# A decoder kernel's routing in four choice groups, turned token rows copied in their own slot, and the inverse of the softmax sums one slot earlier

## The chip, the cores and the metric

The kernel runs on one core of one Trainium2 chip. The metric is device time in microseconds (us). The engines are TensorE (PE; PEld is its weight load), VectorE (DVE), ScalarE (ACT), GpSimd (POOL) and SyncE (SP), which issues most of the DMAs.

## The reference

Two decoder layers work on a tensor X of 8 batches x 256 tokens x 256 features. What matters here is layer 0's second and third part and the same second part of layer 1:

```python
x = x + self_attention(layernorm(x))            # layer 0: window of 64
x = x + cross_attention(layernorm(x), ctx)      # 16 heads of depth 16
xf = layernorm(x)                               # token rows for the router
probs = softmax(xf @ router_w)                  # 8 experts
top_vals, top_idx = top_k(probs, 2)             # two experts for each token
# each expert takes its first 256 tokens for either choice, in token order
y[token] += weight * expert(xf[token])          # 256 -> 1024 -> gelu -> 256
```

Layer 1 has a neural-memory block in place of self-attention, then a cross-attention and another mixture of experts with a router of its own. A token's place at its expert is the count of earlier tokens that chose the same expert, so batches have to be placed in order, with a running count carried from one group of batches to the next.

## The kernel before, in words

The attention of layer 0 is one stream of 16 batches, 8 of self-attention (g = 0 to 7) and 8 of cross-attention (g = 8 to 15). Layer 1's cross-attention is a second stream of 8 (g = 16 to 23). Each batch has 16 heads, and a head is a slot: every engine's program is written out by a loop over slots s, and in each slot it emits whatever is due there. `due(first, s, offset)` gives the batch for which slot s lies `offset` slots behind the batch's first. So an offset is a place in the order of one engine, not a time. Below, z is s - 128, counted from the first cross-attention batch, so that batch b of the cross-attention begins at z = 16 b.

In a slot TensorE computes the scores of the head ten slots ahead (L1076), and the scores transposed of the head itself (L1092, L1095). ScalarE takes their exponential (L1359), GpSimd adds its two halves (L894), VectorE takes the row maximum of the head ten ahead (L710 in cross-attention of layer 0, L707 in layer 1), and every four heads TensorE multiplies by the values (L1145) and sums (L1150, `attend`). The row maxima of four heads go through VectorE (L720, L722), TensorE (L1129), ScalarE (L1350) and a DMA (L1352) into the queries. Once 8 heads are done, VectorE inverts the sums and multiplies (`normalise_heads`, L728 and L731, once for f = 0 and once for f = 1); with both, TensorE projects out (`project_out`, L1166), and VectorE adds the residual (L737) and takes the statistics (L306). `group_root` (L678, 14 small instructions) makes the reciprocal root of the variance.

Beside the cross-attention the token rows of finished batches go to the router: ScalarE normalises the rows (L410), TensorE turns them (`row_transposes`, L422), ScalarE copies the turned rows out of PSUM (`keep_rows_transposed`, L429), TensorE multiplies by the router (`router_logits`, L437) and VectorE copies the logits (L443). In the first stream these are at slots 44, 47, 48, 49 and 50 behind the batch's first for batches 0 to 5; in the second for batches 0 to 3.

The choice of experts is made in groups of batches, `CHOICE`. For each group VectorE chooses (`choose`, five parts, with an exponential of ScalarE at L482), TensorE counts earlier tokens (`count_choice`, L489 and L490), and VectorE copies the counts (`copy_counts`) and places (`place`, three parts, ends in the row numbers at L525 and the weights at L527). GpSimd then scatters the token rows with one indirect DMA per 128 tokens and choice (`scatter`, L541), 32 in all. The experts' first load waits for all 32 (`experts_sync`), and TensorE starts the experts behind it.

An engine works strictly in its own order; semaphores order the engines against each other. TensorE may hold two heads of scores before it waits for their row maximum, and two before it waits for exponentials.

## Time and profile before

| what | value |
|---|---|
| median of 3 timed runs | 1806.16 us (1804.14 to 1809.3) |
| the profiled execution | 1808.8 us, its span 1807.1 us |
| busy in the span | PE 1598.5, DVE 982.1, ACT 694.7, POOL 552.8 us |
| mean granted clock of TensorE | 0.947 |

The span divides into the first attention stream (to about 510 us), the end of routing (to 549), layer 0's experts (to about 790), the memory block (to about 1410), the second attention stream (to about 1670) and the last experts. A row of the timeline gives the start, the duration, the engine, the line and operation, and in brackets how long the engine had stood idle before it and what ended that. A clock of 1.00 is 2.4 GHz, of 0.50 is 1.2 GHz; a window's figure is the mean over the window.

### The profile page before, as it was taken

The numbers are of one execution on the slowest core, as the hardware profiler recorded it, in microseconds if no ns is written. First come the engines' busy times: TensorE is split into PE (matmuls) and PEld (weight loads), VectorE is DVE, ScalarE is ACT, GpSimd is POOL, SyncE is SP. The second block draws the span as 40 slices with busy tenths as digits, with TensorE's granted clock in tenths as the row PEclk, the third lists the DMA queues.
The fourth block names the chain that finished last, engine by engine and source line by source line (L and its number), as shares of the span: only waits on it lengthen the run. The fifth ranks groups of instructions, "written<-read, shape, count | busy, mean of one in ns | idle before, by whom it ended". The sixth has DMA issues, their size and how long they took to land.

```text
span 1807.1 us, 31231 instructions
## 1 busy us (share of the span) xinstructions
PE 1598.5 (88%) x10381; PEld 1220.8 (68%) x10413; DVE 982.1 (54%) x3297; ACT 694.7 (38%) x1677; POOL 552.8 (31%) x782
## 2 busy tenths in 40 slices
PE   4898999989738999959999999999997688888999
PEld 3666665555425666648889899899886455555887
DVE  6888788776741000126534444344453478778464
ACT  2555555454311211203334343343342355554422
POOL 3666555444371011121111120120100356553100
PEclk8999999998868999979999999999998799999999
DMA  7433432222122332340000000000000333120000
GB/s 162 125 102 99 120 100 64 63 54 60 48 79 92 119 126 83 125 149 1 1 1 1 2 1 1 2 1 1 1 1 0 84 101 88 47 67 2 12 19 18
DMA packets 140190, 100.26 MB, mean 55 GB/s; under 512 B 21878, under 2 KB 133555, under 8 KB 139776
## 3 DMA queue, kind: packets, MB, share of 16 engines
q1 hardware_dynamic: 131888, 89.54, 17.7%
q0 software_dynamic: 3072, 7.45, 1.1%
q10 hardware_dynamic: 5072, 1.26, 0.5%
q8 instruction: 87, 1.43, 0.3%
q14 instruction: 71, 0.58, 0.1%
HBM read 42.11 MB, written 18.91 MB: 34 GB/s over the span
## 4 chain that ended last, share of the span: by engine, by line
PE 54%; issue 20%; POOL 16%; DVE 5%; ACT 2%; DMA 1%; SPq 0%; POOLq 0%; DVEq 0%; ACTq 0%
POOL psums L894 12%; PE bank L1524 6%; PE bank L1536 6%; PE bank L1867 4%; PE bank L613 3%; PE bank L603 3%; PE bank L1930 3%; PE bank L1962 3%; PE bank L1905 2%; PE bank L1883 2%; PE bank L1960 2%; PE bank L1951 2%; PE bank L1903 2%; POOL q_part L888 2%; PE bank L1972 1%
## 5 line engine op out<-in xcount | busy, mean ns | idle before, releaser
L894 POOL TENSOR_TENSOR psums<-arena 128x256 f32<-128x256 f32 x384 | 283.7, 745 | 304.2 <-ACT arena L1359 301.0
L1359 ACT ACTIVATE arena<-bank 128x512 f32<-128x512 f32 (+1 forms) x384 | 212.6, 561 | 292.4 <-PE bank L1095 268.8
L1819 POOL TENSOR_TENSOR arena<-arena,ones 128x256 f32<-128x256 f32 x64 | 46.4, 725 | 458.1 <-ACT arena L2052 458.0
L1076 PE MATMUL bank<-arena 96*128 96x256 bf16 (+1 forms) x768 | 147.9, 277 | 34.9 <-DMA arena<-k_part 15.5
L1095 PE MATMUL bank<-arena 98*128 98x256 bf16 (+1 forms) x768 | 144.4, 270 | 4.7 <-DMA arena<-shift_rows 1.5
L1076 PEld LDWEIGHTS bank<-arena 96*128 96x128 bf16 x768 | 57.9, 101 | 111.2 <-issue 35.4
L710 DVE CUSTOM_DVE_ANT_0 masked<-bank,kmask 128x256 bf16<-128x256 f32 x256 | 96.8, 419 | 50.7 <-PE bank L1076 49.0
L1867 PE MATMUL bank<-ctxs,arena 128*128 128x256 f32 (+1 forms) x512 | 120.7, 360 | 0.2 <-issue 0.2
L1524 PE MATMUL bank<-oT,arena 128*128 128x512 f32 x256 | 114.0, 605 | 1.0 <-ACT oT L1548 1.0
L1536 PE MATMUL bank<-arena 128*128 128x256 f32 x512 | 112.6, 381 | 0.7 <-ACT arena L1555 0.7
L707 DVE TENSOR_REDUCE row_top<-bank 128x2 f32<-128x512 f32 x128 | 86.1, 684 | 47.6 <-PE bank L1076 46.4
L1677 DVE TENSOR_TENSOR arena<-bank,C 128x192 f32<-128x192 f32 x128 | 45.5, 356 | 116.4 <-PE bank L1893 113.6
L1536 PEld LDWEIGHTS bank<-arena 128*128 128x128 f32 x512 | 96.8, 190 | 14.8 <-ACT arena L1555 1.5
L1555 ACT ACTIVATE arena<-bank 128x512 f32<-128x512 f32 x64 | 38.2, 597 | 173.3 <-PE bank L1524 173.3
L1145 PE MATMUL bank<-arena,va 128*32 128x256 f32 (+1 forms) x1536 | 103.0, 389 | 0.0
L1095 PEld LDWEIGHTS bank<-arena 98*128 98x128 bf16 x768 | 76.3, 100 | 37.1 <-issue 3.8
L1867 PEld LDWEIGHTS bank<-ctxs,arena 128*128 128x128 f32 x512 | 90.8, 194 | 7.6 <-issue 0.6
L1502 POOL DMA_INDIRECT out_rows<-arena,target x32 | 31.1, 972 | 211.9 <-DVE arena L1478 187.2
L710 DVE CUSTOM_DVE_ANT_0 masked<-bank,band 128x192 bf16<-128x192 f32 x256 | 78.9, 350 | 29.9 <-PE bank L1076 29.0
L1524 PEld LDWEIGHTS bank<-oT,arena 128*128 128x128 f32 x256 | 49.7, 195 | 60.8 <-issue 59.0
L728 DVE RECIPROCAL inverse<-bank 128x256 f32<-128x256 f32 x48 | 84.0, 1751 | 4.7 <-PE bank L1150 4.6
L628 DVE SCALAR_TENSOR_TENSOR X<-bank,cf,X 128x256 f32<-128x256 f32 (+1 forms) x128 | 56.0, 479 | 52.5 <-PE bank L613 51.6
(337 smaller groups left out, 3521.7 us busy)
## 6 DMA issues: line engine op xcount, KB each, us to landing
arena<-k_part SPq DMA_DIRECT2D x288, 64.0 KB, 2.4
arena<-q_part SPq DMA_DIRECT2D x282, 64.0 KB, 2.4
arena<-in_L_ffn_w SPq DMA_DIRECT2D x16, 1024.0 KB, 7.7
xe_rows<-arena SPq DMA_DIRECT2D x16, 257.0 KB, 4.1
arena<-xe_rows SPq DMA_DIRECT2D x16, 257.0 KB, 8.7
out_rows<-arena SPq DMA_DIRECT2D x16, 256.0 KB, 4.1
ctxs<-in_ctx SPq DMA_DIRECT2D x16, 256.0 KB, 3.0
arena<-in_L_attn_w_kv SPq DMA_DIRECT2D x2, 1024.0 KB, 4.9
```

The costliest lines, as they stand in the source:

```text
L628: ins = nc.vector.scalar_tensor_tensor(X[:, b * TJ + j, :], bank[3 + e % 3][:, j * D:(j + 1) * D], cf[:, b * TJ + j, e:e + 1], X[:, b * TJ ...
L707: nc.vector.reduce_max(row_top[:, i, :], src[:, 0:TJ * cols].rearrange("p (j k) -> p j k", j=TJ), AX.X).then_inc(s_mx, 1)
L710: last = nc.vector.tensor_tensor_reduce(masked[:, i % 2, j, 0:cols], src[:, j * cols:(j + 1) * cols], mask[:, j, 0:cols], 1.0, -3.0e38, AL ...
L728: nc.vector.reciprocal(inverse[:], bank[4 + f][:, S:2 * S]).then_inc(s_rc, 1)
L894: nc.gpsimd.tensor_tensor(psums[:, i % 8, :], probsT[:, i % 8, 0, :], probsT[:, i % 8, 1, :], ALU.add).then_inc(s_ps, 1)
L1076: last = nc.tensor.matmul(bank[i % 2][:, j * cols:(j + 1) * cols], qS[0:STACK, g % 2, head_of(i), j * P:(j + 1) * P], kS[0:STACK, g % 2, h ...
L1095: last = nc.tensor.matmul(to[:, k * cols:(k + 1) * cols], kS[0:SHIFTED, g % 2, head_of(i), k * P:(k + 1) * P], qS[0:SHIFTED, g % 2, head_o ...
L1145: nc.tensor.matmul(bank[4 + f][32 * c:32 * c + 32, span(cols, k)], va[:, g % 2, k, 4 * f + c, HD * s:HD * s + 32], probsT[:, (4 * r + c) % ...
L1359: nc.scalar.activation(to, frm, ACT.Exp).then_inc(s_ex, 1)
L1524: last = nc.tensor.matmul(bank[2 + f % 2][:], w1[:, r, k, f * P:(f + 1) * P], xeT[:, k, :], start=k == 0, stop=k == DH - 1)
L1536: last = nc.tensor.matmul(bank[4 + c // 2][:, (c % 2) * D:(c % 2 + 1) * D], hT[:, f, c * P:(c + 1) * P], w2[:, r, f, :], start=f == 0, sto ...
L1867: last = nc.tensor.matmul(to[:, 0:cols], w[:, k, :], x_[:, k, S - cols:S], start=k == 0, stop=k == DH - 1)
```

## The change

The choice has four groups in place of three: batches 0 to 2, 3 and 4, 5 and 6, and 7. The tables of root groups follow, so that batches 6 and 7 have roots of their own. In both streams the turned rows are copied at slot 47, the slot of the turning, in place of 48. In both streams `normalise_heads` stands at slots 11 and 19 in place of 12 and 20. The steps of the choice get other slots: group 0 is chosen at z = 83 to 93 in place of 99 to 109; batches 5 and 6 are turned and multiplied at z = 119 to 127 between the heads; groups 1 and 2 are counted and placed before the last residual add. Twelve scatters (in place of six) stand between the head sums of GpSimd, at every second slot from z = 104 in place of every slot from 122.

The diff, cut to its core; the new waits stand in `project_v`, the removed ones in `turn_shifts` and `project_out`.

```diff
-        CHOICE = ((0, 4), (4, 6), (6, 8))
+        CHOICE = ((0, 3), (3, 5), (5, 7), (7, 8))
...
-                    if (g := due(first, s, 12 + 8 * f)) is not None:
+                    if (g := due(first, s, 11 + 8 * f)) is not None:
                         normalise_heads(g, f)
...
-                    for part, at_ in enumerate((99, 101, 102, 103, 109)):
+                    for part, at_ in enumerate((83, 85, 86, 87, 93)):
                         if z == at_:
                             choose(dve, 0, part)
...
-                    if B * H + 122 <= s < B * H + 128:
-                        i = s - B * H - 122
-                        scatter(pool, i // TOPK, i % TOPK)
+                    if z in range(104, 128, 2):
+                        scatter(pool, (z - 104) // 2 // TOPK, (z - 104) // 2 % TOPK)
...
                 if B + 4 <= g < 2 * B:
                     pe.wait_ge(s_lgc, g - B - 3)
+                    if g == 2 * B - 1:
+                        pe.wait_ge(s_cc, 2)
...
                     pe.wait_ge(s_shc, HEADS * g + 2)
                     if g == 2 * B - 1:
                         pe.wait_ge(s_lgc, 5)
-                        pe.wait_ge(s_cc, 2)
...
             def project_out(g):
                 L = g // B
-                if g == 2 * B - 1:
-                    pe.wait_ge(t_k, 6)
...
-                    if s == lo + H * b + 48:
+                    if s == lo + H * b + 47:
                         keep_rows_transposed(act, first // 2, b, bank[6])
```

On ScalarE, this is the piece around the copy of the turned rows of batch 0, before and then after. L1359 of before (L1380 of after) is the exponential of a head, L1338 (L1359) the second cast of queries and then of keys, L1350 and L1352 (L1371 and L1373) the shift copy and its DMA.

```order
L1331 ACTIVATE kT<-bank,bk 128x256 x2
L1333 CAST k_part<-kT 128x512
L1359 ACTIVATE arena<-bank 128x512
L1338 CAST q_part<-qT 128x512
L1359 ACTIVATE arena<-bank 128x512
L1338 CAST k_part<-kT 128x512
L1350 CAST shift_rows<-bank 8x256
L1352 DMA arena<-shift_rows 2x4x256
L429 COPY xr<-bank 128x512
L1359 ACTIVATE arena<-bank 128x512 x4
```

```order
L1352 ACTIVATE kT<-bank,bk 128x256 x2
L1354 CAST k_part<-kT 128x512
L1380 ACTIVATE arena<-bank 128x512
L1359 CAST q_part<-qT 128x512
L430 COPY xr<-bank 128x512
L1380 ACTIVATE arena<-bank 128x512
L1359 CAST k_part<-kT 128x512
L1371 CAST shift_rows<-bank 8x256
L1373 DMA arena<-shift_rows 2x4x256
L1380 ACTIVATE arena<-bank 128x512 x4
```

The copy moved ahead of one exponential, a cast, the shift copy and a DMA issue.

On VectorE, this is the piece around the second inverse (f = 1) of the second cross-attention batch, before and then after. Two rows of masked and row_top each are the row maximum of one half of a head, so four are a head.

```order
L710 ISA masked,row_top<-bank,kmask 128x256
L710 ISA row_top 128x1
L728 RECIPROCAL inverse<-bank 128x256
L731 TENSOR_TENSOR oT<-inverse,bank 128x256
L710 ISA masked,row_top<-bank,kmask 128x256
L710 ISA row_top 128x1
L710 ISA masked,row_top<-bank,kmask 128x256
L710 ISA row_top 128x1
L720 TENSOR_SCALAR shift<-row_top 128x2x4
```

```order
L711 ISA row_top 128x1
L729 RECIPROCAL inverse<-bank 128x256
L732 TENSOR_TENSOR oT<-inverse,bank 128x256
L711 ISA masked,row_top<-bank,kmask 128x256
L711 ISA row_top 128x1
L711 ISA masked,row_top<-bank,kmask 128x256
L711 ISA row_top 128x1
L711 ISA masked,row_top<-bank,kmask 128x256
L711 ISA row_top 128x1
L711 ISA masked,row_top<-bank,kmask 128x256
L711 ISA row_top 128x1
L721 TENSOR_SCALAR shift<-row_top 128x2x4
```

The inverse moved ahead of the row maximum of one head; between it and the shift parts there are now two heads in place of one.

On TensorE, this is the end of the first stream, from the last turning beside the heads to the last count, before and then after.

```order
L422 MATMUL bank<-ident,arena 128x128 x4
L437 MATMUL bank<-router,xr 128x8 x4
L1145 MATMUL bank<-arena,va 32x256 x8
L1150 MATMUL bank<-psums,which 32x256 x4
L1166 MATMUL bank<-Wo,oT 128x256 x4
L489 MATMUL bank<-chosen,earlier 128x64
L490 MATMUL bank<-chosen,ones 128x64
L422 MATMUL bank<-ident,arena 128x128 x8
L437 MATMUL bank<-router,xr 128x8 x8
L489 MATMUL bank<-chosen,earlier 128x64
L490 MATMUL bank<-chosen,ones 128x64
```

```order
L438 MATMUL bank<-router,xr 128x8 x4
L1156 MATMUL bank<-arena,va 32x256 x8
L1161 MATMUL bank<-psums,which 32x256 x4
L490 MATMUL bank<-chosen,earlier 128x64
L491 MATMUL bank<-chosen,ones 128x64
L1175 MATMUL bank<-Wo,oT 128x256 x4
L423 MATMUL bank<-ident,arena 128x128 x4
L438 MATMUL bank<-router,xr 128x8 x4
L490 MATMUL bank<-chosen,earlier 128x32
L491 MATMUL bank<-chosen,ones 128x32
```

The count of the last group but one now stands ahead of the last output projection (L1166, L1175), and behind that projection one batch is turned and multiplied in place of two.

## Rows read from the trace of the kernel before

**Rows 1.** Windows of two stretches: us, PE, PEld, DVE, ACT, POOL busy, PEclk, DMA.

```profile
335.00:490.00 155.00, 133.32 (x987) 82.18 (x1005) 110.56 (x437) 69.72 (x139) 67.00 (x83) 0.88 0.22 59
1436.00:1670.00 234.00, 201.04 (x1682) 128.09 (x1681) 184.66 (x350) 128.38 (x254) 125.63 (x153) 0.94 0.25 63
```

**Rows 2.** Windows of single batches, first and second attention stretch.

```profile
309.75:338.42 28.67, 26.04 (x221) 16.75 (x223) 26.79 (x102) 16.32 (x33) 15.54 (x20) 1.00 0.29 70
338.42:371.83 33.41, 30.54 (x232) 19.61 (x236) 21.67 (x85) 17.03 (x34) 15.75 (x21) 0.90 0.22 55
371.83:405.92 34.09, 30.46 (x232) 19.22 (x236) 26.76 (x103) 16.91 (x34) 15.60 (x20) 0.90 0.23 58
1493.53:1520.45 26.92, 22.99 (x208) 14.98 (x200) 24.53 (x54) 16.26 (x33) 15.82 (x20) 1.00 0.30 76
1520.45:1550.38 29.93, 26.02 (x220) 16.87 (x220) 21.83 (x37) 17.13 (x34) 16.92 (x21) 0.94 0.27 68
```

**Rows 3.** TensorE's waits, 60 to 490 and 1436 to 1670: total, times, longest.

```profile
PE bank L437 <- ACT xr L429: 10.4, 5, 2.2
...
PE bank L1166 <- DVE oT L731: 5.5, 15, 2.0
...
PE bank L437 <- ACT arena L429: 9.9, 4, 2.6
PE bank L1166 <- DVE oT L731: 6.9, 7, 2.2
```

**Rows 4.** Timeline of one batch: start, duration, engine, line, operation, idle before.

```profile
335.68 0.66 PE L422 MATMUL bank<-ident,arena 128*128 128x128 f32 x4
...
338.03 0.36 ACT L1350 CAST shift_rows<-bank 8x256 bf16<-8x256 f32 x1
...
338.41 0.65 ACTq L1352 DMA_DIRECT2D arena<-shift_rows  x1
...
339.10 0.58 ACT L429 COPY xr<-bank 128x512 f32<-128x512 f32 x1 [0.72 <-ACT shift_rows L1350]
...
339.83 1.85 PE L437 MATMUL bank<-router,xr 128*128 128x8 f32 x8 [2.15 <-ACT xr L429]
```

**Rows 5.** Window behind that router product.

```profile
339.83:346.10 6.27, 6.27 (x40) 3.61 (x41) 1.21 (x7) 0.95 (x2) 1.60 (x3) 0.50 0.35 86
```

**Rows 6.** Timeline at the end of the first cross-attention.

```profile
474.54 1.03 PE L437 MATMUL bank<-router,xr 128*128 128x8 f32 x8 [1.70 <-ACT xr L429]
...
483.76 1.75 DVE L728 RECIPROCAL inverse<-bank 128x256 f32<-128x256 f32 x1
...
486.02 3.64 PE L1166 MATMUL bank<-Wo,oT 128*128 128x256 f32 x8 [1.99 <-DVE oT L731]
```

**Rows 7.** Timeline from the scatters in the attention to the last one.

```profile
496.75 1.21 POOL L541 DMA_INDIRECT xe_rows<-arena,row  x1 [0.18 <-issue]
...
506.49 0.94 PE L1150 MATMUL bank<-psums,which 128*32 128x256 f32 x8 [3.23 <-POOL psums L894]
...
509.85 3.75 PE L1166 MATMUL bank<-Wo,oT 128*128 128x256 f32 x8 [2.42 <-issue]
...
513.69 0.69 DVE L737 TENSOR_TENSOR X<-X,bank 128x512 f32<-128x512 f32 x1 [2.27 <-issue]
...
523.49 0.17 DVE L443 COPY logits<-bank 128x16 f32<-128x16 f32 x1 [1.03 <-PE bank L437]
...
525.13 0.17 DVE L443 COPY logits<-bank 128x16 f32<-128x16 f32 x1 [1.46 <-PE bank L437]
...
533.55 0.17 DVE L525 CAST row<-slot 128x8 uint32<-128x8 f32 x1
...
534.52 0.97 POOL L541 DMA_INDIRECT xe_rows<-arena,row  x1 [1.73 <-DVE row L525]
...
543.46 0.97 POOL L541 DMA_INDIRECT xe_rows<-arena,row  x1 [0.30 <-issue]
```

**Rows 8.** The page's group of GpSimd's head sums.

```profile
L894 POOL TENSOR_TENSOR psums<-arena 128x256 f32<-128x256 f32 x384 | 283.7, 745 | 304.2 <-ACT arena L1359 301.0
```

More of the change, by code:

```diff
@@ L393, in decoder_kernel @@
         EXPS = len(CHOICE)
-        TOKENS = {0: (B * H, 6), 2: (0, 4)}
-        ROOTED = ((5, 5, 6, 6, 7, 7, 8, 8), (9, 9, 10, 10, 11, 11, 11, 11))
+        TOKENS = {0: (B * H, 5), 2: (0, 4)}
+        ROOTED = ((5, 5, 6, 6, 7, 7, 8, 9), (10, 10, 11, 11, 12, 12, 12, 12))
         def rows_of(k, t):
@@ L826, in attention_dve @@
                         number_tokens(dve)
-                    for part, at_ in enumerate((99, 101, 102, 103, 109)):
+                    for part, at_ in enumerate((83, 85, 86, 87, 93)):
                         if z == at_:
                             choose(dve, 0, part)
-                    if z == 115:
+                    if z == 99:
                         copy_counts(dve, 0, bank[7][:, 64:])
-                    if 116 <= z < 119:
-                        place(dve, 0, z - 116)
-                    for part, at_ in enumerate((130, 131, 131, 133, 133)):
+                    if 100 <= z < 103:
+                        place(dve, 0, z - 100)
+                    for part, at_ in enumerate((115, 117, 118, 119, 119)):
                         if z == at_:
                             choose(dve, 1, part)
-                    if z == 140:
-                        copy_counts(dve, 1, bank[7])
+                    if z == 121:
+                        copy_counts(dve, 1, bank[0])
+                    if 121 <= z < 124:
+                        place(dve, 1, z - 121)
+                    if z in (123, 129):
+                        copy_logits(dve, 0, 5 + (z - 123) // 6, bank[1])
+                    for part, at_ in enumerate((129, 130, 130, 131, 131)):
+                        if z == at_:
+                            choose(dve, 2, part)
+                    if z == 133:
+                        copy_counts(dve, 2, bank[0])
                         for part in range(3):
-                            place(dve, 1, part)
-                    if z in (142, 143):
-                        copy_logits(dve, 0, z - 136, bank[2 + z % 2])
+                            place(dve, 2, part)
+                    if z == 142:
+                        copy_logits(dve, 0, 7, bank[2])
                     if z == 144:
                         for part in range(5):
-                            choose(dve, 2, part)
+                            choose(dve, 3, part)
                     if z == 145:
-                        copy_counts(dve, 2, bank[4])
+                        copy_counts(dve, 3, bank[4])
                         for part in range(3):
-                            place(dve, 2, part)
+                            place(dve, 3, part)
                 if first:
@@ L912, in attention_pool @@
                 else:
-                    if s == B * H + 122:
+                    z = s - B * H
+                    if z == 104:
                         pool.wait_ge(s_zd, 16 * 16)
@@ L1242, in attention_pe @@
                     z = s - B * H
-                    if z == 114:
-                        pe.wait_ge(s_lgc, 5)
+                    if z == 98:
+                        pe.wait_ge(s_lgc, 4)
                         count_choice(pe, 0, bank[7][:, 64:])
-                    if z == 134:
+                    if z == 119:
+                        pe.wait_ge(s_mx, H * 2 * B)
+                        row_transposes(pe, 0, 5, bank[1])
+                    if z == 120:
+                        count_choice(pe, 1, bank[0])
+                    if z == 122:
+                        pe.wait_ge(t_k, 6)
+                        router_logits(pe, 0, 5, bank[1])
+                    if z == 125:
+                        pe.wait_ge(s_cc, 4)
+                        row_transposes(pe, 0, 6, bank[0])
+                    if z == 127:
                         pe.wait_ge(s_lgc, 6)
-                        count_choice(pe, 1, bank[7])
+                        router_logits(pe, 0, 6, bank[1])
+                    if z == 132:
+                        count_choice(pe, 2, bank[0])
                     if z == 140:
-                        pe.wait_ge(s_mx, H * 2 * B)
+                        pe.wait_ge(s_lgc, 7)
+                        row_transposes(pe, 0, 7, bank[1])
+                    if z == 142:
                         pe.wait_ge(s_ex, H * 2 * B)
-                        for b in (6, 7):
-                            row_transposes(pe, 0, b, bank[b % 2])
-                    if z in (142, 143):
-                        router_logits(pe, 0, z - 136, bank[2 + z % 2])
+                        router_logits(pe, 0, 7, bank[2])
                     if z == 145:
-                        count_choice(pe, 2, bank[4])
+                        count_choice(pe, 3, bank[4])
                 if first:
@@ L1492, in experts_pool @@
                     pool.wait_ge(s_row, u + 1)
-                for i in range(TJ * lo * TOPK if u else 6, TJ * hi * TOPK):
-                    scatter(pool, i // TOPK, i % TOPK)
+                    for i in range(TJ * lo * TOPK, TJ * hi * TOPK):
+                        scatter(pool, i // TOPK, i % TOPK)
             pool.wait_ge(s_oz, 16 * 16)
```

24 lines of the change are left out of this document (11 added, 13 removed).

## The prediction

> **What bounds the kernel now.** I read the windows of the two cross-attention stretches first, then windows of single batches, then TensorE's waits there, and last the timeline of one batch and of the end of the first attention. In the two stretches TensorE is busy 133.3 of 155 us and 201.0 of 234 us, VectorE 110.6 and 184.7, the others about half or less [rows 1]: TensorE sets the pace, and what counts is its idle time and its clock. The granted clock is not full: 0.88 and 0.94. The batches show why. A batch whose token rows are turned for the router but whose router product falls into the next one takes 28.67 us at a clock of 1.00; the two behind it, with the router's product, take 33.41 and 34.09 us at 0.90; in the second attention it is 26.92 us at 1.00 against 29.93 at 0.94 [rows 2]. The list of waits names the place: before the router's product (L437) TensorE waits for ScalarE's copy of the turned rows, 10.4 us in five waits and 9.9 us in four; the next that this change can touch is the output projection (L1166), which waits for VectorE's normalised heads, 5.5 us in 15 and 6.9 us in seven [rows 3]. The timeline shows one such batch: TensorE has turned the rows at 336.34, but ScalarE makes a shift copy at 338.03, issues its DMA, and only then, at 339.10, copies the rows; the product starts at 339.83 after 2.15 us of idling [rows 4]. The 6.27 us that follow run at a granted clock of 0.50, the 1.2 GHz level, with TensorE busy throughout; at 2.4 GHz that is 3.1 us of work [rows 5]. One wait thus costs 2.2 us by itself and up to 3.1 us behind it.
>
> **The change part by part.** The sum is made against the profiled execution, 1808.8 us (span 1807.1); that is 2.6 us above the median of the three timed runs, 1806.16, and inside their spread.
>
> *Turned rows copied at their own slot (47 in place of 48), first attention.* In the order the copy now stands behind one cast of the queries and ahead of the next exponential, the second cast, the shift copy and its DMA issue. Its input is ready at 336.34 [rows 4], so it ends about 336.9, before TensorE wants it at 337.7 (339.83 less 2.15). The wait goes. ScalarE does the same work in another order; what is queued behind the copy is the exponential of the next head, which needs scores that TensorE makes only after the turning, so hardly anything is held up. Of the five waits four are at steady batches (8.7 us; the fifth, 1.70 us, I count with the tail). Without wait and clock loss a batch should take what its neighbour takes plus the router's product, 1.03 us in [rows 6]: 28.67 + 1.0 = 29.7 against a mean of 33.75, so 4.0 us less. Ceiling: 2.2 + 3.1 = 5.3. Floor: 0, if another wait fills in. I take 4.0 for three batches and 3 for the fourth, beside which VectorE now chooses experts: 15 us, ends 0 and 21.
>
> *The same in the second attention*, four waits of 2.5 us: 26.92 + 1.0 = 27.9 against 29.93, so 2.0 each, 8 us in all; ends 0 and 4 x (2.5 + 3.1) = 22. I stay near the rows, since VectorE has 24.5 us of work in that 26.92 us batch.
>
> *Inverse one slot earlier.* Reciprocal and product take 2.26 us (483.76 to 486.02, [rows 6]), and the projection one slot later waits for them. One slot earlier VectorE needs no new wait: in that slot its row maximum comes first, and that needs scores which TensorE issues behind the heads' sums. What then stands behind the inverse is the row maximum of the next slot, wanted two heads later, with two projections of TensorE between. So the small waits go: 3.5 us of the 5.5 (the 2.0 in it is the tail's) and perhaps 4.7 of the 6.9, leaving the longest, 2.2, to the last batch, which has nothing to hide it. Ceiling 8.2, and 1.8 more if a slow projection speeds up; floor 0. I take 5.
>
> *End of the first attention up to its next-to-last projection.* Today: 1.70 us before the router product at 474.54, 1.99 before the projection at 486.02, and that projection takes 3.64 us at the low clock, half of which, 1.8, would be saved; two counting matmuls of some 1.2 us leave for a later slot [rows 6]. Together 6.7; I take 6, ends 2 and 9.
>
> *From there to the last scatter.* Today the projection ends at 489.66, the last residual add comes at 513.69, 24.0 us later, and the last of 32 scatters is out at 544.43, another 30.7 us [rows 6, 7]. In the changed order the choice of batches 3 and 4 is finished, counted and placed, and that of 5 and 6 done whole, before the last residual add; TensorE even counts the third group ahead of its last projection. A group of two batches takes 8.4 us from its logits (525.30) to its row numbers (533.72) [rows 7]. Two are 16.8; some 4 us of one (its choice) already lie there today. So up to 13 us more on VectorE, and 0 if all of it hides behind the attends. Walking the order I find VectorE, ScalarE and TensorE in series once (root of batch 6, its rows, its turning), and VectorE's placing after the count, and get 9. Behind the residual add: four scatters at the end in place of eight, 4 x 1.275 (the eight from 534.52 to 544.43 are 9.9 us) = 5.1 less; one batch of logits in place of two, 525.13 - 523.49 = 1.64 less; groups of half the width, 0.7 less of the 8.4 (an estimate): 7.4 less. GpSimd is free in time: its sums end about 507 [rows 7], and 16 scatters later it is 527, before the last rows. Net +1.6, ends -7 and +6.
>
> *A new wait.* The value projection of the last batch now waits for the first group's counts to be copied. VectorE copies them behind the inverse, 2.26 us, moved into just that slot; TensorE has about one head, 28.67 / 16 = 1.8 us, beside it. I take 1.5 us and as much again for the clock behind it: +3, ends 0 and 6. Behind the waiting projection stand all of TensorE's later heads, so this counts whole.
>
> Six more scatters move into the attention, one per two slots in place of one per slot; today's six, at 1.21 us and less each, were followed by a wait of 3.23 us of the sums for GpSimd at 506.49 [rows 7], which I count as gone with the spreading (inside the 9).
>
> Sum: -15 - 8 - 5 - 6 + 1.6 + 3 = -29.4; 1808.8 - 29.4 = 1779.4. Against the median it would be 1776.8. I put 1778.
>
> **The rivals.** *Refilled waits*: TensorE freed of 2 us runs into VectorE's row maxima or the sums of GpSimd. For it: VectorE is busy 26.79 of 28.67 us in the quick batch [rows 2]. Against: that batch does run in 28.67 us, at full clock. Price: a batch saves 1.2 in place of 3 (first two terms 9 to 10 in place of 23), the rest as above less the 5 of the inverse: 1808.8 - 9.5 - 6 + 4.6 = 1798.
>
> *ScalarE held (slower)*: place, slot 47 of nine batches. The copy waits for the turning in its own slot, and the exponential behind it then comes late by the turning, 0.66, the copy, 0.58 [rows 4], and the way between, about 1.5 us, while the router still finds no rows: it decides once that delay exceeds the two heads by which exponentials run ahead. Then the first two terms turn into + 9 x 1.5 = 13.5, the other terms stand: 1808.8 + 13.5 - 5 - 6 + 4.6 = 1816. Against it: TensorE had idled 2.15 us there with ScalarE's copy as the only thing missing.
>
> *GpSimd bound*: twelve scatters beside the heads' sums. Per two slots two adds of 0.745 us [rows 8] and a scatter of 1.27 make 2.8 us against 2 x 1.8 of TensorE: cover of 0.8 us per pair. If it fails by as much, 12 x 0.4 = 5 us: 1783. The Trainium skill, "SBUF — State Buffer", section "SBUF: two separate sides", says that a DMA issued from GpSimd has its descriptors written by GpSimd itself, and that some VectorE instructions shut it out of the port it needs, so that such a DMA stretches. By that rule scatters beside VectorE's work would be the slower ones. The rows bear it out weakly: the one beside a reciprocal took 1.21 us, later ones 0.97 [rows 7].
>
> *All cashed*: the waits and all of the low clock are won back: -21 - 22 - 8 - 6 + 4.6 = -52, 1756.
>
> **How the numbers follow.** Forecast (1766 to 1790) 0.62, refilled 0.14, all cashed 0.14, GpSimd 0.05, ScalarE held 0.05. Range 1760 to 1798: it takes in the refilled case and most of the way to the full one. 0.3% (5.4 us) is about what a measurement can tell here. Faster by more than that holds in all cases but the held one and a poor end of the refilled one: 0.92; within 0.04; slower 0.04.
>
> **What would show it.** Right: no wait of the router product for ScalarE, the router batches at a clock near 1.00 and about 30 us (28 in the second attention); projections without waits for the normalised heads; four scatters in place of eight behind the last row numbers; the last residual add 28 to 35 us behind the next-to-last projection's end, and the last scatter 20 to 27 us behind that add. Wrong: router batches still at 33 us, because the clock falls for another reason; a wait at the row maxima of the old size; the value projection of the last batch waiting 4 us or more; or a gap between attention and experts that grows by over 6 us.

## The result, and the profile after

The changed kernel takes 1796.68 us (median of 17 runs, 1790.54 to 1800.98), the kernel before 1806.16 (17 runs beside it, 1795.89 to 1813.02): a ratio of 0.995, 95% interval [0.9936, 0.9965]. It is faster, by 9.5 us, where 28 were forecast. The profiled execution took 1795.47 us, its span 1793.7.

Lines after the diff are shifted: the scores' matmuls are L1088 (before L1076), the output projection L1175, the value projection L1077, the router L438, the shift copy L1371, the copy of the turned rows L430, the inverse and its product L729 and L732, the row maximum L711 (second attention L708), the parts of a root L679, the residual add L738.

Windows of the two stretches and of three single batches of the changed kernel, with the columns of [rows 1, 2]:

```profile
306.00:461.00 155.00, 135.58 (x1107) 85.55 (x1107) 126.62 (x492) 78.40 (x159) 78.89 (x95) 0.95 0.27 72
1427.00:1655.00 228.00, 196.91 (x1663) 125.72 (x1664) 183.40 (x345) 126.00 (x250) 124.50 (x152) 0.94 0.25 64
...
306.77:336.24 29.47, 26.14 (x225) 16.80 (x223) 26.29 (x102) 16.71 (x34) 15.93 (x20) 1.00 0.26 66
336.24:364.86 28.62, 27.51 (x236) 18.18 (x236) 21.97 (x85) 16.91 (x34) 15.72 (x21) 1.00 0.27 67
364.86:395.35 30.49, 27.60 (x236) 18.11 (x236) 26.64 (x103) 16.82 (x34) 15.94 (x20) 1.00 0.25 62
```

The forecast's gain is there in the steady batches of the first attention: 33.41 and 34.09 us at a clock of 0.90 [rows 2] became 28.62 and 30.49 at 1.00. In the second attention the mean clock did not move at all: 0.94 before [rows 1] and after. And TensorE's waits from 60 to 490 us (total, times, longest) show what came in place of those in [rows 3]. First the wait of the scores for VectorE's row maxima in the kernel before, which [rows 3] does not hold, then the changed kernel:

```profile
PE bank L1076 <- DVE row_top L710: 9.4, 14, 1.8
```

```profile
PE bank L1088 <- DVE row_top L711: 15.6, 18, 2.3
...
PE bank L438 <- ACT shift_rows L1371: 5.1, 5, 1.6
...
PE bank L1077 <- DVE total L498: 1.8, 1, 1.8
...
PE bank L490 <- DVE logits L444: 1.4, 1, 1.4
...
PE bank L1175 <- DVE oT L732: 0.9, 1, 0.9
```

The wait for the copied rows is gone and the one for the normalised heads fell from 5.5 to 0.9 us, as forecast; in the second attention it fell less, from 6.9 us in seven waits to 5.1 in two. But the router now waits 5.1 us for the shift copy, a second wait that had been hidden behind the first; and the scores' wait for VectorE's row maxima rose from 9.4 to 15.6 us. The first batch behind a root shows both at once (start, duration, engine, line, operation, idle before):

```profile
325.57 1.75 DVE L729 RECIPROCAL inverse<-bank 128x256 f32<-128x256 f32 x1
...
327.70 0.15 DVE L679 TENSOR_TENSOR newton<-rstd 128x4 f32<-128x4 f32 x1
...
328.28 0.16 DVE L679 SCALAR_TENSOR_TENSOR shifted_mean<-mv,rstd 128x4 f32<-128x4 f32 x1
...
328.48 1.09 ACT L411 ACTIVATE arena<-X,shifted_mean,rstd 128x256 f32<-128x256 f32 x2 [3.15 <-DVE shifted_mean L679]
...
329.40 0.38 PE L1088 MATMUL bank<-arena 96*128 96x256 bf16 x2 [0.80 <-DVE row_top L711]
...
335.88 0.36 ACT L1371 CAST shift_rows<-bank 8x256 bf16<-8x256 f32 x1
...
336.29 1.06 PE L438 MATMUL bank<-router,xr 128*128 128x8 f32 x8 [1.59 <-ACT shift_rows L1371]
```

Slot 11 is where the third part of the root of a group of batches already stood. The inverse now stands ahead of it: the four steps of the root come 2.1 us later, ScalarE, which normalises the rows with them, has idled 3.15 us, all that stands behind it on ScalarE is late, and 7 us further on so is the shift copy: from 328.48 to its end at 336.24 ScalarE has no gap. The next-to-last batch of the first attention is worse:

```profile
456.28 1.75 DVE L729 RECIPROCAL inverse<-bank 128x256 f32<-128x256 f32 x1
...
458.40 0.16 DVE L679 TENSOR_TENSOR newton<-rstd 128x4 f32<-128x4 f32 x1
...
459.18 0.42 DVE L711 CUSTOM_DVE_ANT_0 masked<-bank,kmask 128x256 bf16<-128x256 f32 x1
...
460.19 0.58 PE L1088 MATMUL bank<-arena 96*128 96x256 bf16 x2 [2.31 <-DVE row_top L711]
```

Inverse and root keep the row maximum 2.9 us (456.28 to 459.18), TensorE waits 2.31, and the six microseconds around it run at the lower clock level, 1.2 GHz:

```profile
458.00:464.00 6.00, 3.81 (x29) 1.57 (x29) 4.03 (x20) 2.17 (x4) 2.38 (x4) 0.50 0.08 26
```

The clock had fallen before this wait, behind two shorter ones for row maxima (1.15 us before 449.31, 1.51 before 454.75): the matmuls of a head's scores take 0.39 us at 454.75 and already 0.61 at 456.42.

At the end of the first attention the last output projection now starts at 505.46 (509.85 before, [rows 7]), right behind the count of the third group, for which TensorE had waited 4.88 us until VectorE had chosen; the rows behind it:

```profile
510.04 0.69 DVE L738 TENSOR_TENSOR X<-X,bank 128x512 f32<-128x512 f32 x1
...
526.88 0.17 DVE L526 CAST row<-slot 128x4 uint32<-128x4 f32 x1
527.85 0.97 POOL L542 DMA_INDIRECT xe_rows<-arena,row  x1 [7.52 <-DVE row L526]
...
531.68 0.97 POOL L542 DMA_INDIRECT xe_rows<-arena,row  x1 [0.30 <-issue]
...
537.71 1.94 PE L1530 MATMUL bank<-ident,arena 128*128 128x128 f32 x8 [13.39 <-DMA arena<-xe_rows]
```

The residual add before this one stands at 477.36, so these two are 32.7 us apart, where they were 23.1 (from 490.64 to the 513.69 of [rows 7]); from the add to the start of the last scatter it is 21.6 us in place of 29.8.

### The profile page after: what moved, and what is told of

Its sections match the earlier page's. It is cut to its first block, busy times and chain, and to the rows that moved or that the text cites. A ratio compares the mean times of both kernels' runs of the same rounds, so it can differ in the third digit from the quotient of the medians.

```text
span 1793.7 us, 31318 instructions
## 1 busy us (share of the span) xinstructions
PE 1594.5 (89%) x10417; PEld 1219.1 (68%) x10417; DVE 990.3 (55%) x3337; ACT 694.6 (39%) x1678; POOL 554.0 (31%) x782
## 4 chain that ended last, share of the span: by engine, by line
PE 55%; issue 6%; DVE 6%; POOL 5%; ACT 2%; DMA 1%; DVEq 0%; SPq 0%; POOLq 0%; ACTq 0%
PE bank L1542 6%; PE bank L1554 6%; PE bank L1885 4%; PE bank L614 3%; PE bank L604 3%; PE bank L1948 3%; POOL psums L904 3%; PE bank L1980 3%; PE bank L1923 2%; PE bank L1901 2%; PE bank L1978 2%; PE bank L1969 2%; PE bank L1921 2%; PE bank L1990 1%; PE bank L1910 1%
## 5 line engine op out<-in xcount | busy, mean ns | idle before, releaser
L1380 ACT ACTIVATE arena<-bank 128x512 f32<-128x512 f32 (+1 forms) x384 | 213.0, 561 | 273.5 <-PE bank L1107 244.8
L1088 PE MATMUL bank<-arena 96*128 96x256 bf16 (+1 forms) x768 | 146.9, 275 | 44.6 <-DVE row_top L711 16.8
L1088 PEld LDWEIGHTS bank<-arena 96*128 96x128 bf16 x768 | 57.7, 100 | 121.3 <-issue 44.9
L711 DVE CUSTOM_DVE_ANT_0 masked<-bank,kmask 128x256 bf16<-128x256 f32 x256 | 96.6, 419 | 34.8 <-PE bank L1088 33.2
L708 DVE TENSOR_REDUCE row_top<-bank 128x2 f32<-128x512 f32 x128 | 85.9, 684 | 38.7 <-PE bank L1088 38.2
L711 DVE CUSTOM_DVE_ANT_0 masked<-bank,band 128x192 bf16<-128x192 f32 x256 | 78.3, 351 | 28.4 <-PE bank L1088 28.1
L729 DVE RECIPROCAL inverse<-bank 128x256 f32<-128x256 f32 x48 | 84.0, 1750 | 0.3 <-PE bank L1161 0.2
```

The costliest lines, as they stand in the source:

```text
L708: nc.vector.reduce_max(row_top[:, i, :], src[:, 0:TJ * cols].rearrange("p (j k) -> p j k", j=TJ), AX.X).then_inc(s_mx, 1)
L711: last = nc.vector.tensor_tensor_reduce(masked[:, i % 2, j, 0:cols], src[:, j * cols:(j + 1) * cols], mask[:, j, 0:cols], 1.0, -3.0e38, AL ...
L729: nc.vector.reciprocal(inverse[:], bank[4 + f][:, S:2 * S]).then_inc(s_rc, 1)
L1088: last = nc.tensor.matmul(bank[i % 2][:, j * cols:(j + 1) * cols], qS[0:STACK, g % 2, head_of(i), j * P:(j + 1) * P], kS[0:STACK, g % 2, h ...
L1380: nc.scalar.activation(to, frm, ACT.Exp).then_inc(s_ex, 1)
```

## The experiments

The theory after the comparison (A): the copy and the second inverse do what was forecast, and the first inverse at slot 11 takes it away, by meeting the root's third part. The rivals: slot 11 is wrong by itself, root or no root (B); the four groups load VectorE and cost the gain (C). In the diffs "keep" is the copy of the turned rows. The letters in an expectation are its own. All times are medians, and each ratio is to the kernel before, timed beside it (1803.99 to 1805.87); that kernel moved by 1.9 us between the rounds of runs, so a difference of 2 us or so between two rows decides nothing.

| kernel | us | ratio, 95% interval |
|---|---|---|
| copy at 47 alone (keep_only) | 1785.74 | 0.9883 [0.986, 0.9906] |
| inverse at 11 and 19 alone (inv_only) | 1802.0 | 0.9986 [0.9971, 1.0002] |
| four groups alone (route_only) | 1808.55 | 1.0014 [0.9998, 1.0031] |
| changed, inverse 12 and 19 (after_f0_12) | 1780.0 | 0.9862 [0.984, 0.9884] |
| copy and inverse 11, 19, three groups (stream_only) | 1787.86 | 0.9904 [0.9883, 0.9924] |
| copy and inverse 12, 19, three groups (keep_f1) | 1777.65 | 0.9844 [0.9825, 0.9863] |
| changed, root a slot earlier (after_root_early) | 1785.2 | 0.988 [0.9857, 0.9903] |
| the same, inverse 12 and 19 (f0_12_root_early) | 1778.37 | 0.9851 [0.9822, 0.988] |
| changed, shift copy ahead (after_shift47) | 1785.62 | 0.9901 [0.9882, 0.9921] |
| the same, inverse 12 and 19 (after_both) | 1770.54 | 0.9793 [0.9771, 0.9814] |
| that with three groups (keep_f1_shift) | 1764.15 | 0.9774 [0.9746, 0.9803] |
| after_both, first count a slot earlier (after_both_count) | 1761.02 | 0.976 [0.973, 0.9789] |
| that, root a slot earlier (best_12) | 1765.11 | 0.9784 [0.9765, 0.9803] |
| that, inverse 11 and 19 (best_11) | 1771.43 | 0.9816 [0.9795, 0.9838] |

**The three parts alone.** Each stands on the kernel before, keep_only with the first of these edits, inv_only with the second.

```diff
-                    if s == lo + H * b + 48:
+                    if s == lo + H * b + 47:
-                    if (g := due(first, s, 12 + 8 * f)) is not None:
+                    if (g := due(first, s, 11 + 8 * f)) is not None:
```

> The kernel before with one edit: the turned rows are copied at slot 47 in place of 48 in both streams. Theory A (the router's product has a second wait right behind the first, for the shift copy out of the same bank, so most of the old wait stays): the product still waits 0.8 to 1.6 us in the first stream and 1.3 to 2 in the second, now for the shift copy; 4 to 8 us are saved in all, part of it by a better clock. Rival B (the forecast's two terms are right and were lost elsewhere): about 23 us saved, no wait left. Rival C (nothing is saved, the product waits as long as before): within 2 us of before.

Measured −20.1 us, where the forecast's two terms for it make −23. The expectation missed: the second wait is there, as theory A had it, but the gain is nearly that of rival B and not 4 to 8 us. The router's waits of this kernel over the whole span, total, times, longest:

```profile
PE bank L437 <- ACT shift_rows L1350: 9.4, 9, 1.7
```

Of the 20.3 us for the copy of the rows [rows 3] 0.8 are left, in one wait, and 9.4 us are there under another name: the shift copy.

> The kernel before with one edit: VectorE's inverse at slots 11 and 19 in place of 12 and 20, in both streams. Theory A (at slot 11 it stands in the same slot as the third part of a root group, and the row maximum behind both comes late): the projection's waits for the normalised heads go (5.5 and 6.9 us to about 1 and 3), the scores' waits for row maxima grow by 4 to 6 us, and the whole is within 3 us of before. Rival B (the forecast): 5 us saved, row maxima's waits unchanged. Rival C: slower by over 3 us.

−3.9 us, an interval that touches no change, and between theory A's 3 and rival B's 5. The waits are those of A: for normalised heads 0.9 and 5.1 us are left, and for row maxima it is 13.7 us in the first attention (9.4 before) and 11.0 in the second (6.9).

> The changed kernel with the copy of the turned rows back at slot 48 of the batches that stand in the stream's own pattern, and the inverse back at slots 12 and 20: the four groups alone. Theory A (what the front of the tail gains is spent on counting and placing the first group beside the heads, and on the longer way to the last residual add; the four scatters less remain): 0 to 4 us saved. Rival B (the groups bring most of the gain): 8 us or more. Rival C (they cost, and the stream's edits pay for them): slower by 3 us or more. The last residual add should come some 32 us behind the one before it, as in the changed kernel (32.7), against 23 in the kernel before.

The changed kernel with the copy at 48 and the inverse at 12 and 20: +2.7, an interval that reaches just below 1. The parts alone add up to −21.3; together they gave −9.5. So they work against each other.

**The first inverse back at slot 12.**

```diff
-                    if (g := due(first, s, 11 + 8 * f)) is not None:
+                    if (g := due(first, s, (12, 19)[f])) is not None:
```

> The changed kernel with the first inverse of a batch back at slot 12 and the second left at 19, which alone the projection waits for. Theory A (slot 11 collides with the third part of a root group): the waits of the scores for row maxima fall from 15.6 and 10.9 us by some 3 us in each stream, the wait of 2.3 us behind the root of batches 4 and 5 goes, and it is 3 to 7 us faster than the changed kernel. Rival B (the waits come from the choice's steps and not from the inverse): same as the changed kernel within 1.5 us. Rival C: slower, since the first inverse too was worth its move.

1780.0: 16.7 us less than the changed kernel, by one slot of one instruction pair per batch, where 3 to 7 were expected. In this kernel the first batch behind a root has the root's third part ahead of the inverse, and ScalarE waits 1.20 us for it in place of 3.15:

```profile
323.87 0.16 DVE L679 SCALAR_TENSOR_TENSOR shifted_mean<-mv,rstd 128x4 f32<-128x4 f32 x1
324.06 1.09 ACT L411 ACTIVATE arena<-X,shifted_mean,rstd 128x256 f32<-128x256 f32 x2 [1.20 <-DVE shifted_mean L679]
...
324.76 1.75 DVE L729 RECIPROCAL inverse<-bank 128x256 f32<-128x256 f32 x1
```

**With and without the groups.** Both kernels stand on the one before with the copy at 47, the inverse at 11 and 19 (stream_only) or 12 and 19 (keep_f1).

> The kernel before with two of the change's parts, the copy at slot 47 and the inverse at slots 11 and 19; the three choice groups and the end of the first attention stay as they were. Alone the first part gave about -20 us against before and the second -4 (inside its interval, which reaches 1.000). Theory A, the inverse at slot 11 meets the third part of a root group in one slot of VectorE, and what stands behind both (row maximum, key cast, shift copy) then makes the router wait again: the two parts together give less than the copy alone, about 1793 to 1799, router waits of 1.5 us and more in the batches behind a root group, TensorE waiting 14 us and more for row maxima in the first attention. Theory C, the loss comes from the four groups, which load VectorE in the last batches of the first attention: then the two parts add up here, about 1780 to 1784, with router waits of 0.8 us.

1787.86, between the two expectations: beside the copy the inverse gives +2.1, not −4, but the full loss needs the groups too.

> The kernel before with the copy at slot 47 and only the second inverse moved (12 and 19). It stands to the changed kernel with 12 and 19 (1780.0) as without and with the four groups. If the four groups bring nothing by themselves (route_only gave +2.7 against before): 1779 to 1783. If they bring what the forecast's terms of the end say, about -1.4 net with the front of the tail's -6 in it: 1784 to 1787, that is slower than with the groups.

1777.65, a little below both expectations. So the second inverse is worth −8.1 (from 1785.74), and the first at 11 costs +10.2 here (1787.86) and +16.7 with four groups. The groups beside a right inverse cost +2.4 (1780.0), which the runs of that kernel, 1772.22 to 1781.69, do not tell from nothing. TensorE's waits from 60 to 490 us, of stream_only and then of keep_f1:

```profile
PE bank L1076 <- DVE row_top L710: 14.6, 16, 2.9
...
PE bank L437 <- ACT shift_rows L1350: 5.1, 5, 1.6
```

```profile
PE bank L1076 <- DVE row_top L710: 9.9, 14, 1.9
...
PE bank L437 <- ACT shift_rows L1350: 3.4, 5, 0.8
```

Without any change of the groups the first inverse makes the same two waits as in the changed kernel. Theory C falls as the main cause; it stays as a factor.

**Is it the meeting, or the slot?** The three parts of each root go one slot ahead, in the changed kernel (after_root_early) and in after_f0_12 (f0_12_root_early):

```diff
-                        if due(first, s, 25 + part) == done_at:
+                        if due(first, s, 24 + part) == done_at:
```

> The changed kernel, inverse still at 11 and 19, with the three parts of each root group in slots 8, 9 and 10 in place of 9, 10 and 11, so that no root part stands in the inverse's slot. Theory A (the meeting of root part and inverse in slot 11 is what costs): about 1780 to 1785, as the changed kernel with its first inverse back at slot 12 gave 1780.0; waits for row maxima back to about 11 us in the first attention, none above 1.9. Theory B (slot 11 is too early for the first inverse in itself, in every batch, whatever stands beside it): 1793 to 1798, as the changed kernel (1796.7), with the waits for row maxima at 15 us.

1785.2: without the meeting it is 11.5 us less, if the early root costs nothing itself. The waits were expected wrong: those for row maxima stay at 15.6 us in 17 times (longest 1.8); the router's fell from 5.1 to 3.5. That the root's first part now meets the means in slot 8 may be why; it was not tried alone.

> The changed kernel with its first inverse at slot 12 and the root parts in slots 8, 9 and 10. The root early brought the changed kernel from 1796.7 to 1785.2, not to the 1780.0 of the inverse at 12. Theory A (the meeting in slot 11 is the whole loss; the 5 us that were left are what the early root costs itself, as its first part now stands with the means in slot 8): 1784 to 1787 here too. Theory B (slot 11 costs 5 us by itself, even without a root beside it): 1778 to 1782.

1778.37: with no meeting in either, slot 12 is still 6.8 us better than slot 11. Theory A alone is too small; B has a share.

**By which wait, and in which batch.** In after_shift47 the shift copy for the router's bank goes to slot 47, ahead of the rows' copy; its DMA issue stays:

```diff
+                if (g := due(first, s, -1)) is not None:
+                    copy_shifts(g, 1)
...
-                        copy_shifts(g, r)
+                        if r != 1:
+                            copy_shifts(g, r)
+                        load_shifts(g, r)
```

> The changed kernel, inverse at 11 and 19, root parts where they were, with the shift copy ahead of the copy of the rows, so that the router's product has no copy left to wait for. With the inverse at 12 the same edit gave 1770.5 from 1780.0. If the meeting of inverse and root part in slot 11 reaches TensorE through the late shift copy and the router's wait for it: most of the 17 us go with that wait, 1770 to 1776. If it reaches TensorE through the row maxima: the step from 11 to 12 is as large as without the edit, 1784 to 1789, with waits for row maxima of 15 us and more.

1785.62, 11.1 us less than the changed kernel; but moving the first inverse to slot 12 gives 15.1 from here too (1770.54), nearly the 16.7 that it gives without the edit. So the meeting does not reach TensorE through the shift copy alone. What is left are the row maxima, 18.8 and 11.9 us of waits in the two attentions against 14.1 and 8.8 with slot 12, and in the batches behind a root the router waits up to 1.13 us for the copy of the rows, which stands behind the late normalised rows too.

> The quickest kernel so far (1761.0: the changed kernel with the inverse at 12 and 19, the shift copy ahead, the first group's count one slot earlier) with the root parts in slots 8, 9 and 10. The early root gave -1.6 where the inverse stood at 12: 1758 to 1761.

> The same as the kernel beside it, with the first inverse at slot 11 in place of 12: no root part in that slot, no router wait. If slot 11 costs 5 to 7 us by itself, as 1785.2 against 1778.4 says: 1764 to 1768. If those 6.8 us were the clock falling behind the router's remaining waits: no difference, 1758 to 1762.

1765.11 against 1771.43. The early root itself missed its expectation: it gave −1.6 in one kernel (1780.0 to 1778.37) and +4.1 in this one (1761.02 to 1765.11), for which I have no cause; the 11.5 us of the meeting are uncertain by as much. Between the two kernels here slot 11 costs 6.3 us by itself, also where neither a root nor a shift copy is in the way, and their runs do not overlap; so the 6.8 were no chance of one pair. The two profiles say where. Windows from one residual add to the next, of best_12 and then of best_11 (the batch before the next-to-last of the first attention, its last two, a steady one of the second and its last two):

```profile
400.51:435.14 34.63, 30.04 (x258) 19.11 (x255) 28.99 (x112) 17.53 (x35) 17.26 (x21) 1.00 0.26 59
435.14:461.59 26.45, 20.82 (x176) 12.09 (x183) 23.43 (x102) 12.01 (x25) 17.33 (x22) 0.94 0.32 114
461.59:489.55 27.96, 17.96 (x163) 11.38 (x157) 24.12 (x81) 7.99 (x16) 20.05 (x23) 0.88 0.18 62
...
1520.52:1548.77 28.25, 24.53 (x228) 16.44 (x224) 24.45 (x56) 16.75 (x35) 16.94 (x20) 1.00 0.27 63
...
1575.79:1596.22 20.43, 17.38 (x182) 9.48 (x178) 19.66 (x38) 12.43 (x24) 10.75 (x15) 1.00 0.07 18
1596.22:1616.34 20.12, 16.08 (x145) 9.63 (x134) 17.89 (x34) 9.03 (x17) 7.90 (x11) 1.00 0.01 2
```

```profile
400.32:434.94 34.62, 30.03 (x258) 19.10 (x255) 28.89 (x114) 17.52 (x35) 17.27 (x21) 1.00 0.24 56
434.94:464.08 29.14, 21.59 (x176) 12.03 (x183) 23.14 (x102) 12.01 (x25) 17.31 (x22) 0.88 0.29 105
464.08:494.03 29.95, 21.18 (x163) 12.96 (x157) 23.10 (x80) 8.03 (x16) 20.10 (x23) 0.77 0.16 58
...
1527.65:1555.89 28.24, 24.52 (x228) 16.43 (x224) 24.45 (x55) 16.74 (x35) 16.93 (x20) 1.00 0.28 63
...
1582.92:1605.92 23.00, 18.63 (x182) 9.91 (x178) 19.12 (x38) 12.44 (x24) 10.79 (x15) 0.93 0.07 16
1605.92:1627.84 21.92, 17.87 (x145) 10.92 (x135) 17.90 (x33) 9.02 (x17) 7.92 (x11) 0.89 0.01 2
```

In a steady batch the slot makes no difference (28.25 and 28.24). These two executions are 12.6 us apart (that of best_12 is the quickest of its runs). Of that, 2.7 + 2.0 + 2.6 + 1.8 = 9.1 us lie in the last two batches of each attention; another 2.2 lie between the attentions and 1.1 behind the last one, where the edit touches nothing. The timeline of best_11 gives the reason for the next-to-last batches. The first inverse of a steady batch of the second attention, then that of the next-to-last:

```profile
1563.14 1.75 DVE L729 RECIPROCAL inverse<-bank 128x256 f32<-128x256 f32 x1
...
1563.97 1.97 PE L1040 MATMUL bank<-xnT,Wq 128*128 128x256 f32 x8 [0.50 <-ACT ctxT L1334]
...
1565.77 0.38 PE L1090 MATMUL bank<-arena 96*128 96x256 bf16 x2
```

```profile
1589.51 1.74 DVE L729 RECIPROCAL inverse<-bank 128x256 f32<-128x256 f32 x1
1589.64 0.39 PE L1090 MATMUL bank<-arena 96*128 96x256 bf16 x2
...
1591.62 1.28 DVE L708 TENSOR_REDUCE row_top<-bank 128x2 f32<-128x512 f32 x2
1592.45 0.58 PE L1090 MATMUL bank<-arena 96*128 96x256 bf16 x2 [2.20 <-DVE row_top L708]
```

In a steady batch TensorE projects the queries of the batch two ahead, 1.97 us, while VectorE inverts. The next-to-last batch has no batch two ahead and no such projection: TensorE goes on with the heads and waits 2.20 us for a row maximum, and the 3.6 us behind it (1592.4 to 1596.0) run at a clock of 0.53. The first attention has a wait of 1.91 us at the same place (448.16), which best_12 has not. At slot 12 the sums of the heads (1583.73 to 1585.23) cover the inverse, and the wait is 0.60. The last batches are another matter: there TensorE waits no longer in best_11 than in best_12, but runs slower. In the first attention it is busy 21.18 us in place of 17.96 with as many matmuls; in the second the last projection takes 3.78 us behind a wait of 3.35 there, and 1.99 behind one of 3.34 in best_12; and keep_f1 and after_both, with slot 12, have a last batch of 22.1 us as well. So 5.3 of the 9.1 us are shown to come from slot 11; that the 3.8 of the last batches do is not shown.

**The weight of the groups.** keep_f1_shift is keep_f1 with the same move of the shift copy; after_both is the changed kernel with the inverse at 12 and 19 and that move.

> The changed kernel with the first inverse back at slot 12 and, besides, the shift copy that stands behind the router's bank moved ahead of the copy of the turned rows (its DMA issue stays), so that the router's second wait has nothing left to wait for. With 12 and 19 alone the router still waited 3.4 us in the first attention and 6.0 in the second, all for the shift copy. If the wait is only ScalarE's order: these 9.4 us go and some of the low clock behind them, 1768 to 1774. If the shift copy is late because its input, VectorE's cast, is late: the same waits move to the copy of the rows or to the exponentials, 1780 to 1790.

1770.54, −9.5. The 9.4 us of waits for the shift copy are gone; in the second attention 2.4 us for the copy of the rows came in their place, so the router waits 7.0 us less. The waits for row maxima grew, from 11.6 to 14.1 us in the first attention and from 7.3 to 8.8 in the second.

> The kernel before, three choice groups, with three edits: the copy of the turned rows at slot 47, the inverse at slots 12 and 19, and the shift copy ahead of the copy of the rows. It stands to the changed kernel with 12 and 19 and that shift copy (1770.5) as without and with the four groups. If the groups cost 2.4 to 2.7 us, as two pairs so far have it (1780.0 against 1777.65, 1808.55 against 1805.85): about 1768. If the groups gain once the router's waits are gone: 1772 to 1776.

1764.15, below the expected 1768: the move gives 13.5 here, and the four groups cost 6.4 us. In after_both the batch in which the first group is counted takes 37.0 us (399.01 to 436.01), in keep_f1_shift 28.3 (398.22 to 426.52), and what follows gives the rest back only in part. after_both_count takes the count to the slot of the router's product, in whose bank it stands, with one copy round for both:

```diff
-                    if z == 98:
-                        pe.wait_ge(s_lgc, 4)
+                    if z == 97:
                         count_choice(pe, 0, bank[7][:, 64:])
...
-                    if z == 99:
+                    if z == 98:
                         copy_counts(dve, 0, bank[7][:, 64:])
```

> The changed kernel with 12 and 19 and the shift copy ahead (1770.5), and the first group's count right behind the router's product of batch 3, one slot earlier, with its copy beside that of the logits. In batch 13 TensorE waited 1.37 us for the logits' copy before the count and 2.12 us for the counts' copy before the value projection; the batch took 36 us, against 29 without the groups. If these waits make the batch long: both go and some of the choice's weight on VectorE stays, 1764 to 1768. If VectorE's choice of the second group makes it long, through the row maxima: 1769 to 1772, with waits for row maxima in their place.

1761.02, the quickest, and 3 us below what was expected: 2.4% below the kernel before, 35.7 us below the changed one. The value projection starts without a wait (it had waited 1.32 us in after_both), the two batches take 61.1 us in place of 65.1. That locates 4.0 of the 9.5 us; in the profiles another 3.6 lie between the last residual add and the second attention (955.2 against 951.6 us), a stretch that the edit does not touch, and I can't say why. With the count moved the four groups are 3.1 us ahead of the three.

## Why the prediction missed

Measured one upon the other, the parts are: copy −20.1, second inverse −8.1, groups +2.4, together 1780.0, within 2 us of the forecast 1778; then the first inverse, +16.7, to 1796.68. The shortfall of the whole is that of one step, and the rest agrees partly by cancelling.

- *Inverse one slot earlier (−5, ends 0 and 8.2 + 1.8 less).* This step failed. "VectorE needs no new wait" is true of VectorE; the step asked what the inverse waits for, and of what waits for VectorE only the row maximum, "with two projections of TensorE between". It left out the third part of the root, which stands in the same slot behind the inverse and which ScalarE waits for (11.5 us, by moving the root out), and that the last two batches of each attention have none of the two projections: they belong to the batch two ahead. There the next-to-last batch waits (slot 11 by itself costs 6.3 and 6.8 us, of which two profiles place 5.3). A floor of 0 was not a bound. The half that was right is the second inverse, −8.1.
- *The copy, −15 and −8.* Right in kind and nearly in size, −20.1. The sentence "The wait goes" missed that a second wait, for the shift copy, stood behind the first: 3.4 us remain in the first attention and 6.0 in the second of keep_only. I read the 2.15 us in [rows 4] as the copy's alone, though the same rows show the shift copy ending at 338.39 and the copied rows only 1.3 us later, at 339.68: no more than about that could go.
- *End of the first attention (−6) and the new wait (+3).* The next-to-last batch did win: 28.6 us in after_f0_12 against 35.5 in keep_f1, −6.9. But the batch ahead of it pays 36.0 against 29.2, +6.8: in after_f0_12 TensorE waits 1.37 us there for the logits' copy and 2.12 at the value projection (1.78 in the changed kernel), and the counting itself is 0.46 and 0.39; that is 4.3 of the 6.8, the rest I did not trace. The −6 was a shift of work by one batch, and the +3 for the new wait did not cover what that batch pays, though the wait itself, 2.1 where 1.5 were taken, was nearly sized.
- *From there to the last scatter (+9 and −7.4).* Nearly right: from one residual add to the next +9.6 (and +9.0 from keep_f1, 21.1, to after_f0_12, 30.0), from the last add to the experts' first turning 27.7 us in place of 35.7 (513.69 to 549.40), −8.0.
- *GpSimd bound.* Not seen: no wait for its sums is left at the end of the attention, where it was 3.23 us [rows 7]. The row that I read as a scatter made longer by a reciprocal was misread: the first scatter takes 1.21 us in both kernels, in the changed one beside row maxima, the median is 0.98, and the changed kernel's scatter at 457.16, which does stand beside a reciprocal (456.28 to 458.03), takes 0.99. So the Trainium skill's rule on descriptors ("SBUF — State Buffer", section "SBUF: two separate sides") has no row here that bears it out.
- *The rivals.* "Refilled waits" had 1798, and its wait, the row maxima, is the one that came; but it had the freed time refill them, and keep_only shows that it doesn't: 10.0 us there, 9.4 before. It was the inverse. "ScalarE held" fell with keep_only too: the copy at 47 made the kernel faster and not slower.

## What to carry to other kernels

Before moving a long instruction by a slot, list everything that stands in the new slot behind it, on its own engine, and who waits for each; here it was not only the next head but a small step of another loop, which comes once in a group of batches. Then ask what covers the slot in the batches without a successor: here TensorE works two batches ahead, so the last two rounds lack work to hide behind. And a wait that is taken away shows the wait behind it, so look up what else the waiting instruction needs and when that was ready.

## What the runs showed of the hardware

A small step of VectorE can take many times its length while GpSimd adds beside it. In the changed kernel's first attention the row for the shift (L721, 128x8) takes 0.17 us by median and 1.47 at most, and ends where GpSimd's pair of adds ends; duration min/median/max in ns, then the two rows:

```profile
L721 DVE TENSOR_SCALAR shift<-row_top x20: 170/172/1474, 308.1 to 460.8; 128x8 bf16<-128x8 f32 x20
```

```profile
451.08 1.47 DVE L721 TENSOR_SCALAR shift<-row_top 128x8 bf16<-128x8 f32 x1
451.09 1.42 POOL L904 TENSOR_TENSOR psums<-arena 128x256 f32<-128x256 f32 x2
```

The Trainium skill, "SBUF — State Buffer", section "SBUF: two separate sides", describes the port pair that GpSimd and some of VectorE's instructions share as a lock, which whoever comes first keeps for its whole instruction. The row agrees with it in that VectorE's step ends when the adds do, at 452.55 and 452.51; that it lasted through two adds and not one, the row leaves unexplained. What these 1.3 us are worth in the time was not tried.

Waits at TensorE and the clock did not go together simply. In the changed kernel the clock fell to 0.50 at about 456 us, behind the waits of 1.15 and 1.51 us before 449.31 and 454.75, and the wait of 2.31 us before 460.19 came after; while a wait of 0.80 us (329.40) and one of 1.59 (336.29) left both of their batches at 1.00. The waits' total does not tell the time either: from 60 to 490 us the quickest kernel waits 15.9 us for row maxima, in 27 waits and none above 1.8, where the changed one waits 15.6 in 18, the longest 2.3. And with 7.0 us less of the router's waits one pair of kernels gained 9.5 us, the other 13.5.
